# Attention moved from the mixing stage into the score stage of a graph layer, W_fc applied before the sums

### What is the reference?

```python
xn = layernorm(x)
# graph attention
z = (xn @ W_s.T)[src] + (xn @ W_t.T)[dst]
z = where(z >= 0, z, 0.2 * z)
e = (z @ W_attn.T)[:, 0]
alpha = segment_softmax(e, src)               # over the edges of one source
agg = segment_sum(xn[src] * alpha[:, None], dst)
gnn = agg @ W_fc.T + b_fc
# linear attention, 8 heads of 32
q = elu(xn @ wq + bq) + 1; k = elu(xn @ wk + bk) + 1; v = xn @ wv + bv
kv = einsum('lhd,lhe->hde', k, v); k_sum = k.sum(0)
out = einsum('lhd,hde->lhe', q, kv) / (einsum('lhd,hd->lh', q, k_sum) + 1e-6)
x = x + gnn + out @ wo + bo
# mixture of 8 experts, 2 of them for each row
h = layernorm(layernorm(x)) * gamma + beta
top, idx = top_k(h @ Wr + br, 2); w = softmax(top)
x = x + sum_e w_e * (gelu(h @ W1[e] + b1[e]) @ W2[e] + b2[e])
```

### What does the change do?

- `project` makes W_s and W_fc products for the gathered table (so the W_fc product is what gets summed later) and the W_t product apart; it transposes one group ahead, stores the transposed norms by half groups of 250 rows, and makes no queries. The sum over keys is kept as one tile with the values and the key sums.
- `score` turns by eight chunks, and in each turn it does the attention of one half group, in pieces put after the chunks' own work. It writes x + attention + biases to `x0_table`. The target indices that it reads by broadcast are 16 bits wide.
- `aggregate` fills its accumulator from `x0_table` in place of clearing it, and stores it as the layer's sum.
- `mix` loads that sum and only norms, chooses and scatters.

```diff
+            def turn(g, b):
+                pe.wait_ge(xn_ready, g + 1)
+                for k in range(K):
+                    if from_(g, 1):
+                        pe.wait_ge(xnT_ready, (g - 1) * K + k + 1)
+                    for s in range(S):
+                        t = pe.transpose(tp[:, k, s * R:(s + 1) * R], xn[:, b, s, k * P:(k + 1) * P], T.ident[0:R, 0:R])
+                    t.then_inc(xn_turned, 1)
...
-                for k in range(K):
-                    if not first:
-                        pe.wait_ge(xnT_ready, g * K)
-                    for s in range(S):
-                        t = pe.transpose(tp[:, k, s * R:(s + 1) * R], xn[:, b, s, k * P:(k + 1) * P], T.ident[0:R, 0:R])
-                    t.then_inc(xn_turned, 1)
+                if has(g + 1):
+                    turn(g + 1, 1 - b)
                 pe.wait_ge(xnT_ready, g * K + K)
                 for s in range(S):
-                    for out, w, ready, copied in ((p1, w_st, p1_ready, p1_copied), (p2, w_kv, p2_ready, p2_copied)):
-                        if not (first and s < 2):
+                    for out, w, ready, copied in ((p_sf, w_sf, sf_ready, sf_copied), (p_kv, w_kv, kv_ready, kv_copied)):
+                        if not (isinstance(g, int) and g == 0 and s < 2):
                             pe.wait_ge(copied, g * S + s - 1)
                         for k in range(K):
-                            mm = pe.matmul(out[0:R, s % 2, :], xnT[:, k, s * R:(s + 1) * R],
+                            mm = pe.matmul(out[0:R, s % 2, :], xnT[:, b, k, s * R:(s + 1) * R],
                                            w[:, k].rearrange("p a d -> p (a d)"), start=k == 0, stop=k == K - 1)
                         mm.then_inc(ready, 1)
-                for h in range(K):
-                    if not (first and h == 0):
-                        pe.wait_ge(pq_read, (g * K + h) * 2)
+                    if not (isinstance(g, int) and g == 0 and s < 1):
+                        pe.wait_ge(t_copied, g * S + s)
...
+            def load_xT(t):
+                sp.dma_start(xT[:].rearrange("p k n -> p (k n)"),
+                             T.xT_table[bass.ds(t, 1)].rearrange("a p f -> (a p) f")).then_inc(xT_in, 16)
+            def load_x(t):
+                if from_(t, 1):
+                    sp.wait_ge(x0_stored, t * 32)
+                    sp.sem_inc(T.passed, 1)
+                for p, q in SPANS:
+                    sp.dma_start(xb[p:q], x_half[t, p:q]).then_inc(x_in, 16)
+            def store_x0(t):
+                sp.wait_ge(x0_ready, t + 1)
+                sp.sem_inc(T.passed, 1)
+                for p, q in SPANS:
+                    sp.dma_start(x0_half[t, p:q], xb[p:q]).then_inc(x0_stored, 16)
+            def attend(t, n):
+                if n == 6:
+                    load_x(t)
+                if n == 3 and (not isinstance(t, int) or t + 1 < NH):
+                    sp.wait_ge(qm_ready, t + 1)
+                    sp.sem_inc(T.passed, 1)
+                    load_xT(t + 1)
+                if n == 5 and from_(t, 1):
+                    store_x0(t - 1)
...
+            def out_columns(t):
+                act.wait_ge(tr_ready, t + 1)
+                act.copy(oT[:].rearrange("p k n -> p (k n)"), p_q[:, 0:K * HALF]).then_inc(oT_ready, 1)
+            def query_exps(t):
+                act.wait_ge(qpos_ready, t + 1)
+                if from_(t, 1):
+                    act.wait_ge(nd_ready, t)
+                for h in range(K):
+                    last = act.activation(qf[:, h], p_q[:, h * HALF:(h + 1) * HALF], ACT.Exp, bias=b_q[:, h:h + 1])
+                last.then_inc(qexp_ready, 1)
+            def attend(t, n):
+                if n == 0 and from_(t, 1):
+                    out_columns(t - 1)
+                if n == 3:
+                    query_exps(t)
...
+            def queries(t):
+                pe.wait_ge(xT_in, t * 16 + 16)
+                if from_(t, 1):
+                    pe.wait_ge(oT_ready, t)
+                for h in range(K):
+                    for k in range(K):
+                        mm = pe.matmul(p_q[:, h * HALF:(h + 1) * HALF], w_q[:, k, h * P:(h + 1) * P], xT[:, k],
+                                       start=k == 0, stop=k == K - 1)
+                mm.then_inc(qm_ready, 1)
+            def outs(t):
+                pe.wait_ge(oT_ready, t + 1)
+                pe.wait_ge(orow_ready, t + 1)
+                for s in range(2):
+                    for k in range(K):
+                        mm = pe.matmul(p_o[0][0:R, s * D:(s + 1) * D], oT[:, k, s * R:(s + 1) * R], w_o[:, k],
+                                       start=k == 0, stop=k == K - 1)
+                mm.then_inc(wo_ready, 1)
+            def values(t):
+                pe.wait_ge(qf_ready, t + 1)
+                if from_(t, 1):
+                    pe.wait_ge(x0_ready, t)
+                for s in range(2):
+                    for k in range(K):
+                        mm = pe.matmul(p_o[s][0:R, k * KV:(k + 1) * KV], qf[:, k, s * R:(s + 1) * R], T.kvs[:, k], start=True, stop=True)
+                mm.then_inc(nd_ready, 1)
+            def turn_outs(t):
+                pe.wait_ge(orow_ready, t + 1)
+                for s in range(2):
+                    for k in range(K):
+                        mm = pe.transpose(p_q[:, k * HALF + s * R:k * HALF + (s + 1) * R], o_rows[:, s, k * P:(k + 1) * P],
+                                          T.ident[0:R, 0:R])
+                mm.then_inc(tr_ready, 1)
+            def attend(t, n):
+                if n == 1:
+                    queries(t)
+                if n == 2 and from_(t, 1):
+                    outs(t - 1)
+                if n == 5:
+                    values(t)
+                if n == 7:
+                    turn_outs(t)
...
+            def positives(t):
+                dve.wait_ge(qm_ready, t + 1)
+                for h in range(K):
+                    last = dve.tensor_scalar(qpos[:, h], p_q[:, h * HALF:(h + 1) * HALF], b_q[:, h:h + 1], 0.0, ALU.add, ALU.max)
+                last.then_inc(qpos_ready, 1)
+            def features(t):
+                dve.wait_ge(qexp_ready, t + 1)
+                dve.wait_ge(qpos_ready, t + 1)
+                dve.scalar_tensor_tensor(out=qf[:], in0=qf[:], scalar=1.0, in1=qpos[:], op0=ALU.min, op1=ALU.add).then_inc(qf_ready, 1)
+            def out_rows(t):
+                dve.wait_ge(nd_ready, t + 1)
+                if from_(t, 1):
+                    dve.wait_ge(tr_ready, t)
+                halves = [p_o[s][0:R, 0:K * KV].rearrange("p (k c) -> p k c", c=KV) for s in range(2)]
+                for s in range(2):
+                    last = dve.tensor_scalar(den[:, s], halves[s][:, :, P:KV], 1e-6, None, ALU.add)
+                last.then_inc(den_ready, 1)
+                dve.wait_ge(den_ready, t + 1)
+                dve.reciprocal(rec[:], den[:]).then_inc(rec_ready, 1)
+                dve.wait_ge(rec_ready, t + 1)
+                for s in range(2):
+                    last = dve.tensor_tensor(o_rows[:, s].rearrange("p (k h e) -> p k h e", k=K, e=HD),
+                                             halves[s][:, :, 0:P].rearrange("p k (h e) -> p k h e", e=HD),
+                                             rec[:, s].unsqueeze(3).broadcast_to([R, K, HEADS // K, HD]), ALU.mult)
+                last.then_inc(orow_ready, 1)
+            def with_bias(t):
+                dve.wait_ge(x_in, t * 32 + 32)
+                dve.tensor_tensor(xb[:], xb[:], b_out[:, 0].unsqueeze(1).broadcast_to([R, 2, D]), ALU.add).then_inc(x_biased, 1)
+            def residual(t):
+                dve.wait_ge(wo_ready, t + 1)
+                dve.wait_ge(x_biased, t + 1)
+                dve.tensor_tensor(xb[:], xb[:], p_o[0][0:R].rearrange("p (s d) -> p s d", d=D), ALU.add).then_inc(x0_ready, 1)
+            def attend(t, n):
+                if n == 1 and from_(t, 1):
+                    with_bias(t - 1)
+                if n == 2:
+                    positives(t)
+                if n == 3 and from_(t, 1):
+                    residual(t - 1)
+                if n == 4:
+                    features(t)
+                if n == 6:
+                    out_rows(t)
...
-            dve.memset(part[1][:, 0:D], 0.0)
-            for n in range(7):
-                a, z = T.NB * n // 7, T.NB * (n + 1) // 7
-                last = dve.memset(acc[:, a:z, :], 0.0)
-            last.then_inc(cleared, 1)
...
+            dve.wait_ge(acc_in, 32)
...
+            act.dma_start(acc[:, 0:full, :], T.x0_table[0:full * P, :].rearrange("(b p) d -> p b d", p=P)).then_inc(acc_in, 16)
+            act.wait_ge(pad_ready, 1)
+            act.dma_start(acc[0:N - full * P, full, :], T.x0_table[full * P:N, :]).then_inc(acc_in, 16)
...
-            def residual(g, b, u):
-                c = b % 2
-                pe.wait_ge(acts_in[c], (g - c) * (NACT // 2) + NACT)
-                after(pe, xhT_ready, (g - 1) * K)
-                for k in range(K):
```

(127 more changed lines are left out.)

391 lines of the change are left out of this document (163 added, 228 removed).

### What does the profiler show before the change?

One profiled execution on the slowest core, in us unless ns is written; L12 is line 12 of the kernel. 1 busy time (PEld: TensorE's weight loads), 2 busy tenths in 40 slices (PEclk: granted clock), 3 DMA queues, 4 the chain that ended last, 5 costly groups with the idle time before them and its releaser, 6 DMA issues. The chain is left out here.

```text
span 6703.4 us, 119389 instructions
## 1 busy us (share of the span) xinstructions
PE 5560.5 (83%) x27202; PEld 4239.7 (63%) x27203; DVE 3851.6 (57%) x15089; ACT 2715.4 (41%) x5187; POOL 2656.7 (40%) x2196
## 2 busy tenths in 40 slices
PE   7887577778888888888678878999969999699996
PEld 3443466666666677777566667777846666466664
DVE  4444677777777777777666666677733333323332
ACT  2222344444444444445577666666611111122221
POOL 0000588888877888888100000000003333434443
PEclk9999799999999999999899999999976666599998
DMA  3333999999999999999677666666643333344445
GB/s 106 106 94 100 279 288 290 292 289 289 291 285 285 290 293 288 290 291 290 175 168 168 154 158 145 157 151 146 146 140 89 88 89 89 101 83 78 82 85 125
DMA packets 940582, 1232.05 MB, mean 184 GB/s; under 512 B 312661, under 2 KB 776383, under 8 KB 940105
## 3 DMA queue, kind: packets, MB, share of 16 engines
q1 hardware_dynamic: 486183, 717.71, 39.2%
q0 software_dynamic: 413376, 464.45, 27.6%
q10 hardware_dynamic: 40802, 47.85, 2.2%
HBM read 886.59 MB, written 353.97 MB: 185 GB/s over the span
## 5 line engine op out<-in xcount | busy, mean ns | idle before, releaser
L687 POOL DMA_INDIRECT sc_src_p<-rows_table,sc_src_i x1600 | 1990.6, 1244 | 493.6 <-issue 461.8
L1268 PE MATMUL ag_part<-ag_rows,ag_hot 125*128 125x256 f32 x4752 | 1154.2, 396 | 223.0 <-DVE ag_hot L1161 221.6
L803 PE MATMUL sc_zt<-sc_src_p,all_ident 125*125 125x256 f32 x3200 | 822.5, 402 | 444.0 <-DMA sc_src_p<-rows_table,sc_src_i 443.3
L1268 PEld LDWEIGHTS ag_part<-ag_rows,ag_hot 125*128 125x128 f32 x4752 | 900.6, 196 | 410.5 <-DVE ag_hot L1161 295.5
L803 PEld LDWEIGHTS sc_zt<-sc_src_p,all_ident 125*125 125x125 f32 x3200 | 589.0, 193 | 655.2 <-DMA sc_src_p<-rows_table,sc_src_i 577.3
L732 ACT ACTIVATE sc_z<-sc_zt 125x1024 f32<-125x1024 f32 x400 | 409.7, 1024 | 1267.1 <-PE sc_zt L803 1240.2
L839 DVE SCALAR_TENSOR_TENSOR sc_z<-sc_zt,sc_z 125x1024 f32<-125x1024 f32 x400 | 489.9, 1225 | 676.0 <-ACT sc_z L732 674.4
L778 PE MATMUL sc_zt<-ed_pt,sc_hot_first 128*125 x3200 | 772.1, 384 | 6.3 <-ACT sc_hot_first L710 6.3
L1437 POOL IOTA mx_eight_i<- 125x32 int32 x1 | 0.2, 167 | 1711.3 <-POOLq L64 1711.3
L1236 ACT ACTIVATE ag_rows<-ag_rows,ag_att 125x256 f32<-125x256 f32 x1600 | 660.2, 495 | 18.5
L778 PEld LDWEIGHTS sc_zt<-ed_pt,sc_hot_first 128*125 128x125 f32 x3200 | 575.9, 190 | 75.6 <-issue 6.5
(11 more groups left out here) (255 smaller groups left out, 7495.8 us busy)
## 6 DMA issues: line engine op xcount, KB each, us to landing
spill<-sc_src_p SPq DMA_DIRECT2D x400, 448.0 KB
ag_rows<-spill SPq DMA_DIRECT2D x200, 896.0 KB
sc_dst_b<-dst_flat SPq DMA_DIRECT2D x400, 250.0 KB
ag_low_b<-low_flat SPq DMA_DIRECT2D x200, 250.0 KB, 6.4
ex_x<-lists SPq DMA_DIRECT2D x52, 520.0 KB
sc_src_p<-rows_table,sc_src_i POOLq DMA_INDIRECT x1600
spill<-sc_src_p SPq DMA_DIRECT2D x400, 52.0 KB
ag_rows<-spill SPq DMA_DIRECT2D x200, 104.0 KB
```

The costliest lines, as they stand in the source:

```text
L687: pool.indirect_dma_start(out=src_p[:, b, j].rearrange("p a d -> p (a d)"), out_offset=None, in_=T.rows_table.rearrange("n a d -> n (a d)" ...
L803: mm = pe.matmul(zt[0:R, b % 2, j, :], T.ident[0:R, 0:R], src_p[:, b, j, 0, :], start=False, stop=False, skip_group_check=True)
L1268: mm = pe.matmul(part[k][:, 0:D], hot[k][:, t], rows[:, b, k * J + t], start=t == 0, stop=t == J - 1)
```

### How fast was the old version?

| what | value |
|---|---|
| median of 3 runs | 6697.9 us (6696.49 to 6704.65) |
| the profiled execution | 6705.09 us, span 6703.4 us |
| busy: PE, DVE, ACT, POOL | 5560.5, 3851.6, 2715.4, 2656.7 us |
| score, 1200 to 2000 us | PE 646.36, DVE 584.46, ACT 345.93, POOL 640.39 us busy, clock 0.97, DMA 289 GB/s, share 1.00 |
| start of aggregation, 3240 to 3260 us | PE 0, DVE 16.51 us busy; seven clears of the accumulator, 21.3 us in all |
| store of the accumulator, 4910 to 4930 us | all engines idle, DMA 348 GB/s |
| mixing, 5300 to 5400 us | PE 92.47, DVE 36.88, ACT 14.07, POOL 36.97 us busy, clock 0.65, DMA 91 GB/s |

### Did it help?

New time over old: 0.925, so faster.

The changed kernel takes 6198.2 us (median of 4 runs, 6191.6 to 6202.4) against 6701.2 us for the kernel before on the same chip: a ratio of 0.925, 95% interval 0.9239 to 0.9261. The profiled execution is the fastest of the four, with a span of 6189.5 us; the table compares it with the profiled execution before (span 6703.4 us), so its differences make 514 us where the medians make 503.

A forecast was written before the change was run, and what follows sets the result against it. TensorE was taken to bound the old mixing stage, GpSimd the new one and the score stage. 6698 - 440 (mixing) + 20 (score) - 65 (projection) + 28 (aggregation) = 6241; predicted 6240 us, 8 in 10 between 6160 and 6330.

The forecast's parts named there:

- The step: Mixing stage: PE sets the pace before; with the moved work gone, GpSimd bounds it at about 15 us a group.
- 440 was forecast: Mixing stage: it runs from about 4950 to 5840 us, becomes 450, and so loses about 440 us.
- The 35 us a group: Old mixing stage: the output product's 208 records are 13 groups in some 450 us, about 35 us each.
- 28 steps of 15.5 and a start: Mixing stage after the change: 28 steps of 15.5 us and a start make 450 us.
- +20 us: Score stage: GpSimd sets the pace, the attention at 0.8 us a chunk barely fits PE's idle 1.1; stage grows 20 us.
- the 2% of bytes saved: Score stage: DMA carries about 2% fewer bytes, with index rows halved and 768 KB per half group added.
- 65 us forecast: Projection: transposing a group ahead and narrow target products in place of the queries give back 65 us.
- 66.5 + 42.4 us of waiting: Projection before: PE idles 66.5 us for the copied transposes and 42.4 us for the query features.
- 28 us forecast: Aggregation: waits for a 12.8 MB load at about 300 GB/s in place of 21 us of clearing, +28 us.
- The way to the other side: Score stage: attention chain stops PE and gathers some 10 us in each of 50 half groups; about 6740 us; slower 0.02.

### Why was the prediction right in its total and wrong in its parts?

The forecast was 6240 us, between 6160 and 6330, and faster; measured were 6198.2. Its parts were off in both directions.

**The main cause is the mixing stage, and it was foreseen.** The step said that TensorE sets the pace there, and that once attention, W_fc and residual are gone, GpSimd's scatters do at some 15 us a group. Measured: 31.6 us a group before, 15.8 after; the stage took 462 us less (966.4 to 504.3), where 440 was forecast. The 35 us a group that the forecast read for TensorE were right: the output products of one group began 34.2 us after those of the one before from 5100 us on, and the 31.6 us of the scatters are less because the first of them came late. The 22 us more come from the stage after, for which the forecast had 450 us, 28 steps of 15.5 and a start: the 25 groups of scatters took 395. It takes both halves: with the attention alone left out of the old stage it took 280 us less, with W_fc alone left out 31. TensorE stayed over 90% busy in both, at a granted clock of 0.50 and 0.51 against 0.65, so that less work went through at a lower clock (of its two levels, 1.2 and 2.4 GHz, nearly all at the lower one): the same product of 128x8 took 357 ns instead of 272. Why the clock fell is not shown.

**The score stage took the attention almost for free, as forecast, but by a narrower path than was said.** +20 us were put on it. The gathers took 11 us more and the last pieces of attention another 12 at the end. Leaving the attention out gave nothing in the length of the gathers (2494.8 against 2493.8 us), so GpSimd's gathers set the pace, and 0.8 us a chunk of TensorE fitted into its idle time. The 11 us are thus not the attention's, and their cause is open: the gathers of the new stage took 2493.8 to 2510.8 us in the five kernels that have it unaltered, those of the old one 2475.2 to 2485.6 in three. That 23 us stand beside the 20 forecast for the attention is luck. The forecast named the 2% of bytes saved but gave them no weight; yet with wide target indices (and even without the attention) the gathers took 2575.5 us, 81 more, with GpSimd waiting 67.4 us for spills instead of 12.8 in a stretch of 1600 us. With wide indices the stage would have grown by some 80 us or more (an estimate from that run; the attention with wide indices was not run).

**The projection was mis-sized: 65 us forecast, 131 measured.** The forecast read 66.5 + 42.4 us of waiting and took only about 60% of it. All of it went, TensorE being without a gap from 100 to 500 us, and the clock came on top: the granted clock in that stretch rose from 0.97 to 1.00, and a 512-wide record went from 624 to 597 ns. With only the early transposing undone the projection took 173 us more, so this one step is worth more than the whole gain of the stage: the rest of its rearrangement, without it, left the stage 42 us longer than before the change. Why is not shown. Of the 173 us, 108.6 were waits and 66 products that ran slow after them. The Trainium skill, in "TensorE: Matmul & The Clock Gate", section "HAM oscillation — how this bites in real kernels", tells of bursts of matmuls with a wait for a transfer between them: the wait throttles the engine, and the next burst starts cold. The trace agrees, with a wait for ScalarE's copies in place of a transfer: four records took 3.77 us after a wait of 4.61 us against 1.88 without, at a granted clock of 0.62 in the 7 us behind the wait and 1.00 after that.

**The aggregation was mis-sized: 28 us forecast, 58 measured.** The forecast had the stage wait for the load of its accumulator, 12.8 MB at about 300 GB/s, in place of 21 us of clearing. By these numbers that is 43 - 21 = 22 us, not 28. Filling the accumulator from memory put the first addition 64.6 us behind the first row load, not 36.0; with the accumulator cleared again it was 35.9. These 29 us are near the forecast partly by luck, since neither the rate nor the wait was as said. The load took 61 us, some 210 GB/s, with other loads beside it, and landed 4.5 us before the first addition. The addition came 9.5 us behind ScalarE's first activation, with the fill as with the clearing, and ScalarE stood 55.16 us at the issue of its second transfer.

The other 29 us are a term that the forecast did not have, and they have nothing to do with the fill or the attention. They are idle time of VectorE with no releaser, in front of the first instruction of a chunk in the aggregation's loop: 341.4 us before and 370.2 after. Four more one-column writes ahead of the loop made that 386.7 us, sixteen made it 330.3; the loop took 1674.2 and 1618.5 us instead of 1664.0, and the kernel 6213.0 and 6160.0 us. So the fill and the attention can both stay and the 29 us go: a shift of the code by a few instructions decides. The Trainium skill, in "Runtime: NRT & Kernel Launch", section "Instruction fetch mechanics", says that a taken branch to code outside what the engine holds stalls until it is fetched. The trace is in keeping with that: the variation sits in one long wait for each turn of the register loop (23 or 24 of over 2 us, 179 us in all before, 198 after, 153 with the sixteen writes), and packets of the queue of instruction transfers land in all of these waits but one or two. No row says whose instructions the packets hold, and why one position of the code waits longer than another is open.

The total came as near as 42 us because errors cancel: against the forecast the mixing stage lost 22 us more, the projection 66 more, the aggregation cost 30 more and the score stage 3 more, so that, with 2 us in the experts, the span fell by 514 us where the terms made 457. The way to the other side, a chain of attention that stops the gathers, did not come about: GpSimd waited 16.0 us for spills and 15.9 for indices in 1600 us.

### What carries over to other kernels?

Work that fills a dense stage of TensorE goes well into the idle time of a stage that another engine paces, if the transfers of that stage have room as well: price the bytes beside the matmuls. Taking work out of a stage of many small matmuls may return little while TensorE still sets the pace; what pays is to take out enough that another engine takes over, and before that to close the gaps, since a gap is paid again in slow matmuls. A difference of half a per cent between two kernels with register loops, as the 29 us in 6200 here, can be the position of their instructions; before it is given a cause, shift the code by a few idle instructions and measure again.

### What did the runs show of the hardware?

- The position of instructions moved a loop of 1600 us by 56 us (1674.2 with four idle writes ahead of it, 1618.5 with sixteen), in waits of VectorE in which packets of the instruction queue land.
- Less work for TensorE went with a lower clock: with a fifth of the records of the old mixing stage left out (1548 in 600 us against 1937), the granted clock was 0.51 instead of 0.65, and the stage took 31 us less of 966.
- A wait of 4.6 us once in a group of the projection was followed by products of 3.77 and 2.80 us instead of 1.88, at a granted clock of 0.62.
- ScalarE's issue of the second, small transfer for the fill of the accumulator took 55.16 us, behind a first of 12.7 MB, and its first activation of the stage began only at 3182.92 us. In five other kernels that fill the accumulator the same issue took 54.7 to 56.4 us. The fill itself landed at 3187.9 us, so issuing it from elsewhere could bring the first addition forward by 4.5 us at most (an estimate from these times; it wasn't tried). The timeline of the changed kernel, 3120 to 3215 us:

```profile
3126.06 0.43 ACTq L1461 DMA_DIRECT2D ag_acc<-x_table  x1
...
3127.66 55.16 ACTq L1463 DMA_DIRECT2D ag_acc<-x_table  x1
...
3182.92 1.13 ACT L1441 ACTIVATE ag_low_off<-ag_low_b,ag_minus_lane 128x1000 bf16<-128x1000 bf16 x1 [67.07 <-issue]
```
